# One operand of VectorE's two-tensor operations from a PSUM bank, in a graph network's scatters, max pass and attention

## The chip, the cores and the metric

One core of one Trainium2 chip runs the kernel. The metric is the device time of one execution in microseconds, as the median of several runs; less is better.

## The reference

Four graph layers, each added to its input and layer-normed, on 12,500 nodes of 128 features and 200,000 edges. Cut to what matters here (`seg` is a sum or maximum over all edges with the same key):

```python
# L0 (sage): the maximum over the edges of each src node
agg = segment_max(H[dst], src)
x = layernorm(x + concat([H, where(deg > 0, agg, 0)]) @ W.T + b)

# L1 (attention, two layers of 4 heads x 32)
h = (x @ W).reshape(n, HEADS, HID)
e = leaky_relu(a_l[src] + a_r[dst], 0.2) * ew[:, None]
ex = exp(e - segment_max(e, dst)[dst])
out = segment_sum(h[src] * (ex / segment_sum(ex, dst)[dst])[:, :, None], dst) + b

# L2 (mlp): gather h2[dst], two small matmuls per edge, segment_sum by src
# L3 (gcn): segment_sum(edge_weight * h3[dst], src)
```

## The kernel before

The kernel first sorts the edges by node: it counts the keys, and then two scatters (`build_place`, prefixes `pls` and `pld`, 1563 chunks of 128 edges each) compute each edge's slot and write its record there. After that every edge pass walks 1664 chunks of 128 edges: GpSimd gathers the rows of a chunk with one indirect DMA, VectorE builds a one-hot matrix by comparing a row of counting numbers with the chunk's keys, TensorE multiplies by it, and VectorE adds the product to the accumulator in SBUF. The passes run one after the other: max (`mx`), attention twice (`ga`, `gb`), mlp (`ml`) and gcn (`gc`), with passes over the nodes between them. Units of four chunks go through rings of buffers, four deep in the scatters and the max pass and sixteen in attention; a scatter's ScalarE, VectorE and the load of a record wait until the scatter four units earlier has landed. The counting numbers lie in SBUF, as `T.iota1_f` and `T.iota_b`.

Of the kernel before, what the change touches and what calls it, by code (L numbers as in the profile page):

```python
# [23 lines left out]
P = 128  # L24
# [392 lines left out]
def build_place(nc, T, X, by_src):  # L417
# [13 lines left out]
    with ExitStack() as ctx:  # L431
# [4 lines left out]
        meta_ready, pool_step, m_in = S("meta_ready"), S("pool_step"), S("m_in")  # L436
        attr_in = [S(f"attr_in{k}") for k in range(4)]

        def sb(n, shape, dt):
            return ctx.enter_context(nc.sbuf_tensor(f"{name}_{n}", shape, dt))  # L440

        def pb(n):
            return ctx.enter_context(nc.psum_tensor(f"{name}_{n}", [P, 512], F32))
# [9 lines left out]
        table = [sb(f"table{k}", [P, NT], F32) for k in range(2)]  # L453
        ps_lo = [pb(f"ps_lo{k}") for k in range(2)]
        ps_key = [pb(f"ps_key{k}") for k in range(2)]
# [13 lines left out]
        with nc.Block() as block:  # L469
# [63 lines left out]
            @block.vector  # L533
            def _(dve):
                dve.sem_inc(rows_free, 2)
                dve.sem_inc(at_read, 2)

                def front(i, g, m):
                    k = g % 2
                    n = i * 4 + g  # L540

                    dve.wait_ge(table_at, i * ROWCH + (U * (g - 1) + 1 + BASE))
                    lo = meta[:, 4 * g:4 * g + m, bass.ds(i, 1), 2].squeeze(2)
                    hi = hicol[:, :].rearrange("p (b r) -> p b r", r=R)[:, 4 * g:4 * g + m, bass.ds(i, 1)].squeeze(2)
                    nc.vector.tensor_tensor(lo_hot[k][:, 0:m, :], repeat(T.iota1_f[:, :], m), spread(lo, P), ALU.is_equal)
                    nc.vector.tensor_tensor(hi_hot[k][:, 0:m, :], repeat(T.iota_b[:, 0:NT], m), spread(hi, NT), ALU.is_equal)
                    dve.wait_ge(rows_ready, n + 1)
                    nc.vector.tensor_scalar(lo_hot_t[k][:, 0:m * P], ps_lo[k][:, 0:m * P], T.part_f[:, 0:1], None,
                                            ALU.is_equal).then_inc(hot_ready, 1)
                    wait_again(dve, slots_ready, i * 4 + (g - 1))  # L550
                    for j in range(m):
                        ins = nc.vector.scalar_tensor_tensor(
                            out=same[k][:, j, :], in0=ps_key[k][:, j * P:(j + 1) * P],
                            scalar=col[:, :].rearrange("p (b r) -> p b r", r=R)[:, 4 * g + j, bass.ds(i, 1)],
                            in1=T.before[:, :], op0=ALU.is_equal, op1=ALU.mult, accum_out=rank[k][:, j:j + 1])
                    ins.then_inc(rows_free, 1)

                def back(i, g, m):
# [10 lines left out]
                        .then_inc(slots_ready, 1)  # L569

                front(0, 0, U)
                for g in range(4):
# [12 lines left out]
            def _(pe):  # L585
# [10 lines left out]
                def rows(i, g, m):  # L596

                    k = g % 2
                    pe.wait_ge(rows_free, i * 4 + (g + 1))
                    pick = T.ident_b[0:R, bass.ds(i, 1)].broadcast_to([R, P])  # L600
                    pick128 = T.ident128_b[0:R, bass.ds(i, 1)].broadcast_to([R, P])
                    a, b = g * U * P, (g * U + m) * P
                    nc.tensor.matmul(ps_lo[k][:, 0:m * P], pick, lo_b[:, a:b], start=True, stop=True)
                    nc.tensor.matmul(ps_key[k][:, 0:m * P], pick, lo_b[:, a:b], start=True, stop=False)
                    nc.tensor.matmul(ps_key[k][:, 0:m * P], pick128, hi_b[:, a:b], start=False, stop=True)\
                        .then_inc(rows_ready, 1)

                def unit(i, g, m):

# [3 lines left out]
                    for j in range(m):  # L613
                        if j:
                            count((j + 1) % 2, k, j - 1)
                        elif not (isinstance(i, int) and i == g == 0):
                            count((j + 1) % 2, 1 - k, U - 1)
                        count((j + 1) % 2, k, j).then_inc(table_at, 1)
                        pe.wait_ge(table_read, i * ROWCH + (U * g + j + 1))
                        if j == 0:  # L620
# [4 lines left out]
                for g in range(4):  # L625
                    rows((g + 1) // 4, (g + 1) % 4, U)
                    unit(0, g, U)
                with pe.Fori(1, EROWS) as i:
                    for g in range(4):
                        rows(i + (g + 1) // 4, (g + 1) % 4, U)  # L630
                        unit(i, g, U)
                for g in range(TAILU):
                    if g + 1 < TAILU:
                        rows(EROWS, g + 1, min(U, TAILCH - U * (g + 1)))
                    unit(EROWS, g, min(U, TAILCH - U * g))
        T.moves.close(lambda g, j: EROWS + (U * g + j < TAILCH))
# [119 lines left out]
def build_max_edges(nc, T, X):  # L756
# [5 lines left out]
    with ExitStack() as ctx:  # L762
        S = Sems(nc, ctx, "mx")
        idx_ready, turned, scanned, back, vals_ready = S("idx_ready"), S("turned"), S("scanned"), S("back"), S("vals_ready")
        hot_ready, picked, added, pool_step = S("hot_ready"), S("picked"), S("added"), S("pool_step")
        cleared, m_in = S("cleared"), S("m_in")
        reset_in = [S(f"reset_in{k}") for k in range(4)]

# [10 lines left out]
        hot = [sb(f"hot{k}", [P, U, P]) for k in range(2)]  # L779
        ps_x, ps_b, ps_n = ([pb(f"ps_{n}{k}") for k in range(2)] for n in "xbn")  # L780

        with nc.Block() as block:
# [20 lines left out]
            @block.vector  # L803
            def _(dve):
                nc.vector.memset(T.acc[:, :], 0.0).then_inc(cleared, 1)

# [16 lines left out]
                def unit(i, g):  # L823
                    if then := near(i, g, 3):
# [9 lines left out]
                    wait_again(dve, picked, n - 1)  # L834
                    nc.vector.tensor_tensor(hot[g % 2][:, :, :], repeat(T.iota1_f[:, :], U),
                                            spread(T.last_src[:, bass.ds(i * 4 * U + g * U, U)], P),
# [60 lines left out]
def build_gat(nc, T, X, name):  # L897


    with ExitStack() as ctx:  # L900
# [4 lines left out]
             "turned", "exped", "ex_copied", "scaled", "col_ready", "hx_ready", "summed", "added", "cleared", "waited",  # L905
             "spread_out", "pool_step", "part_at", "parted"))
        flags_in = [S(f"flags_in{k}") for k in range(2)]

# [11 lines left out]
        ar_left = [sb(f"ar_left{k}", [P, NT, HEADS]) for k in range(2)]  # L920
        dst_end = [sb(f"dst_end{k}", [P, U, HEADS]) for k in range(2)]
        z = [sb(f"z{k}", [P, HEADS, GB]) for k in range(2)]
# [15 lines left out]
        scale = [sb(f"scale{k}", [P, HEADS]) for k in range(2)]  # L938
        ps_t = [ctx.enter_context(nc.psum_tensor(f"{name}_ps_t{k}", [P, 2 * U * P], BF16)) for k in range(2)]
        ps_a, ps_c = pb("ps_a"), pb("ps_c")  # L940
# [25 lines left out]
        with nc.Block() as block:  # L966
# [37 lines left out]
            def _(dve):  # L1004
# [12 lines left out]
                def make_hot(i, s):  # L1017
                    wait_again(dve, summed, i * GS + (s + 1 - GS))
                    nc.vector.tensor_tensor(hot_b[s][:, :, :], repeat(T.iota1_f[:, :], U),
                                            spread(T.m_dst[:, bass.ds(chunk(i, s), U), 2], P), ALU.is_equal)\  # L1020
                        .then_inc(hot_ready, 1)

                def add_ends(i, s):

                    dve.wait_ge(ar_read, i * GS + (s + 1))
                    nc.vector.tensor_reduce(dst_end[s % 2][:, :, :], ps_a[:, 0:U * 3 * HEADS]
                                            .rearrange("p (u r h) -> p u h r", r=3, h=HEADS), AX.X, ALU.add)\
# [5 lines left out]
                                            rows[s][:, :, HID].rearrange("p (u h) -> p u h", h=HEADS),  # L1033
                                            dst_end[s % 2][:, :, :], ALU.add).then_inc(z_ready, 1)

# [71 lines left out]
                def weigh(i, s):  # L1107

                    k, c = s // BU, (s % BU) * U
                    dve.wait_ge(ex_copied, i * 2 + (k + 1))  # L1110
                    r = rows[s][:, :, 0:HID]
                    nc.vector.tensor_tensor(r, r, spread(ex[k][:, c:c + U, :].rearrange("p u h -> p (u h)"), HID), ALU.mult)\  # L1112
                        .then_inc(hx_ready, 1)
                found = []

                def add(i, s):
# [4 lines left out]
                    for j in range(U):  # L1121
                        wait_again(dve, added, i * (GS * U) + (U * s + j))
                        acc = T.acc[:, bass.ds(tiles[j] * ROW, ROW)]
                        if j == 0 and s % BU == 0:
# [9 lines left out]
                            .then_inc(added, 1)  # L1134

                make_hot(0, 0)
                make_hot(0, 1)
# [37 lines left out]
            def _(act):  # L1175
                def copy_hot(i, s):
                    act.wait_ge(hot_turned, i * GS + (s + 1))
                    wait_again(act, ar_read, i * GS + (s - 1))
                    nc.scalar.copy(hot_t[s % 2][:, :], ps_t[s % 2][:, 0:U * P]).then_inc(hot_copied, 1)

# [41 lines left out]
            def _(pe):  # L1222
                def turn_hot(i, s):
                    pe.wait_ge(hot_ready, i * GS + (s + 1))
                    wait_again(pe, hot_copied, i * GS + (s - 1))
                    for j in range(U):
                        ins = nc.tensor.transpose(ps_t[s % 2][:, j * P:(j + 1) * P], hot_b[s][:, j, :], T.ident_b[:, :])
                    ins.then_inc(hot_turned, 1)
# [993 lines left out]
```

## Time and profile before

| what | before |
|---|---|
| median of 3 runs | 17318.75 us (17306.3 to 17319.9) |
| the profiled execution's own time, its span | 17317.43 us, 17315.5 us |
| busy: PE, DVE, ACT, POOL | 11704.7, 11631.3, 3603.4, 11635.0 us |
| POOL, indirect DMAs of the attention's second layer (L976, `gb`) | 1664, mean 1011 ns, idle before them 515.7 us |
| DVE two-tensor operations with both inputs in SBUF, `ga`, 416 each | L1112 687 ns, L1019 685 ns, L1032 188 ns |
| the same, `mx`, 416 | L835 690 ns |
| the same, `pls`, 390 each | L545 694 ns, L546 562 ns |
| DVE, one input in PSUM: `pls` L562, 390; `ml` L1388, 416 | 562 ns; 687 ns |

No engine is busy for more than 68% of the span, but the span is a series of stages. A group's row gives the busy time, the mean of one instruction, and the idle time of the engine just before the group with what ended it. An idle time put down to "issue" is one in which the engine waited for nothing that the profile shows.

### The profile page before, as it was taken

How to read it: one execution, taken by the hardware profiler on the slowest of the kernel's cores; microseconds unless marked ns; L12 is line 12 of the kernel's file. 1: busy time of each engine (PE TensorE's matmuls, PEld its weight loads, DVE VectorE, ACT ScalarE, POOL GpSimd, SP SyncE). 2: the span in 40 equal slices, each digit the busy share in tenths (PEclk: the TensorE clock that was granted, in tenths of full speed). 3: DMA queues.
4: the chain of work that ended last, by engine and by line, in shares of the span. 5: the costliest groups of instructions: out<-in, count | busy, mean ns of one | idle time of the engine just before them, and what ended most of it. 6: DMA issues, size and time to landing. Idle time of an engine off the chain costs nothing. (4 is left out here: it accounts for less than half of the span.)

```text
span 17315.5 us, 300248 instructions
## 1 busy us (share of the span) xinstructions
PE 11704.7 (68%) x63207; PEld 9137.0 (53%) x63208; DVE 11631.3 (67%) x33998; ACT 3603.4 (21%) x9389; POOL 11635.0 (67%) x11616
## 2 busy tenths in 40 slices
PE   4777777777756666555555455554599999766665
PEld 2455555555535555444444444444488888533333
DVE  6877787877756666456666466666777777644445
ACT  0011121111111111122222222222344444300000
POOL 0177777777767777367777577775566666577776
PEclk9955555555567777655555555555799999755555
DMA  6033336000063333422222322223333333422223
GB/s 284 29 101 101 101 102 60 2 2 2 2 58 77 77 77 77 71 58 53 54 53 53 47 54 54 54 54 52 83 85 85 85 85 85 83 52 52 52 52 63
DMA packets 1351437, 1155.02 MB, mean 67 GB/s; under 512 B 549127, under 2 KB 1178695, under 8 KB 1337338
## 3 DMA queue, kind: packets, MB, share of 16 engines
q0 software_dynamic: 366272, 661.64, 17.9%
q1 hardware_dynamic: 931005, 483.17, 10.6%
q10 hardware_dynamic: 53792, 6.82, 0.8%
q14 instruction: 322, 2.64, 0.1%
q8 instruction: 46, 0.75, 0.0%
HBM read 871.26 MB, written 285.88 MB: 67 GB/s over the span
## 5 line engine op out<-in xcount | busy, mean ns | idle before, releaser
L512 POOL DMA_INDIRECT s_rec_src<-pls_rec,pls_slot x1563 | 1580.2, 1011 | 1237.1 <-ACT pls_rec L524 761.6
L1353 POOL DMA_INDIRECT ml_rows<-s_h2row,ml_idx x1664 | 1607.6, 966 | 972.0 <-DVE ml_idx L1372 573.9
L976 POOL DMA_INDIRECT ga_rows<-s_hrow,ga_idx x1664 | 1694.8, 1018 | 516.7 <-issue 465.6
L790 POOL DMA_INDIRECT mx_rows<-s_xpad,mx_idx x1664 | 1628.1, 978 | 605.8 <-issue 436.3
L976 POOL DMA_INDIRECT gb_rows<-s_hrow,gb_idx x1664 | 1682.2, 1011 | 515.7 <-issue 441.2
L1549 POOL DMA_INDIRECT gc_rows<-s_h3row,gc_idx x1664 | 1597.2, 960 | 559.4 <-issue 472.6
L512 POOL DMA_INDIRECT s_rec_dst<-pld_rec,pld_slot x1563 | 1571.9, 1006 | 496.3 <-issue 377.5
L1595 PE MATMUL gc_ps<-gc_rows,gc_hot 128*128 128x128 f32 x3328 | 1277.2, 497 | 872.2 <-DMA gc_rows<-s_h3row,gc_idx 469.9
L1595 PEld LDWEIGHTS gc_ps<-gc_rows,gc_hot 128*128 128x128 f32 x3328 | 832.0, 312 | 1317.3 <-DMA gc_rows<-s_h3row,gc_idx 897.7
L622 PE MATMUL pls_ps_at<-pls_table,pls_lo_hot_t 128*128 128x98 f32 x3126 | 1037.7, 448 | 457.6 <-ACT pls_table L530 456.6
L622 PE MATMUL pld_ps_at<-pld_table,pld_lo_hot_t 128*128 128x98 f32 x3126 | 1030.8, 446 | 462.5 <-ACT pld_table L530 461.1
L1285 PE MATMUL gb_ps<-gb_rows,gb_hot 128*128 128x132 f32 x3328 | 831.7, 427 | 486.1 <-DVE gb_rows L1112 302.6
L1285 PE MATMUL ga_ps<-ga_rows,ga_hot 128*128 128x132 f32 x3328 | 828.4, 425 | 481.5 <-DVE ga_rows L1112 300.2
L863 PE MATMUL mx_ps_x<-ident,mx_rows 128*128 128x128 f32 x1664 | 554.4, 382 | 844.4 <-DMA mx_rows<-s_xpad,mx_idx 838.5
L622 PEld LDWEIGHTS pls_ps_at<-pls_table,pls_lo_hot_t 128*128 128x128 f32 x3126 | 794.1, 312 | 543.0 <-ACT pls_table L530 540.3
L622 PEld LDWEIGHTS pld_ps_at<-pld_table,pld_lo_hot_t 128*128 128x128 f32 x3126 | 787.7, 310 | 547.7 <-ACT pld_table L530 544.7
L1285 PEld LDWEIGHTS gb_ps<-gb_rows,gb_hot 128*128 128x128 f32 x3328 | 718.2, 315 | 552.6 <-issue 255.0
L1285 PEld LDWEIGHTS ga_ps<-ga_rows,ga_hot 128*128 128x128 f32 x3328 | 715.0, 313 | 547.5 <-issue 241.2
L863 PEld LDWEIGHTS mx_ps_x<-ident,mx_rows 128*128 128x128 f32 x1664 | 291.7, 179 | 1081.8 <-DMA mx_rows<-s_xpad,mx_idx 1061.8
L1499 PE MATMUL ml_ps_f<-w,ml_hid 128*128 128x128 f32 x6656 | 853.5, 281 | 0.8 <-ACT ml_hid L1454 0.8
L1406 DVE TENSOR_TENSOR acc<-acc,ml_ps_s 128x128 f32 x1664 | 477.6, 287 | 505.2 <-PE ml_ps_s L1507 314.6
L1490 PE MATMUL ml_ps_h<-ml_sin,w 128*128 128x512 f32 x1664 | 805.2, 606 | 0.7 <-ACT ml_sin L1448 0.7
(437 smaller groups left out, 29072.9 us busy)
## 6 DMA issues: line engine op xcount, KB each, us to landing
s_rec_src<-hist_zeros SPq DMA_DIRECT2D x104, 1056.0 KB, 25.1
ml_attr<-s_rec_src SPq DMA_DIRECT2D x416, 256.0 KB
pls_rec<-in_edge_attr_dram SPq DMA_DIRECT2D x390, 256.0 KB
mx_reset<-s_reset_src SPq DMA_DIRECT2D x416, 128.0 KB, 3.0
mx_rows<-s_xpad,mx_idx POOLq DMA_INDIRECT x1664, 2.5
ga_rows<-s_hrow,ga_idx POOLq DMA_INDIRECT x1664, 2.6
gb_rows<-s_hrow,gb_idx POOLq DMA_INDIRECT x1664, 2.6
ml_rows<-s_h2row,ml_idx POOLq DMA_INDIRECT x1664, 2.5
```

Source lines behind the costliest of these rows:

```text
L512: pool.indirect_dma_start(target[:, :], bass.IndirectOffsetOnAxis(ap=slot[g][:, j:j + 1], axis=0), rec[g][:, j, :], None).then_inc(T.moves ...
L622: nc.tensor.matmul(ps_at[k][:, j * NT:(j + 1) * NT], lo_hot_t[k][:, j * P:(j + 1) * P], table[j % 2][:, :], start=True, stop=True).then_in ...
L790: pool.indirect_dma_start(rows[g][:, j, :], None, X.xpad[:, :], bass.IndirectOffsetOnAxis(ap=idx[g][:, j:j + 1], axis=0))\
L863: ins = nc.tensor.transpose(ps_x[g % 2][:, j * P:(j + 1) * P], rows[g][:, j, :], T.ident[:, :])
L976: pool.indirect_dma_start(rows[s][:, j * HEADS:(j + 1) * HEADS, :].rearrange("p h c -> p (h c)"), None, X.hrow[:, :], bass.IndirectOffsetO ...
L1285: ins = nc.tensor.matmul(ps[s % 2][j // 2][:, (j % 2) * ROW:(j % 2 + 1) * ROW], hot[s % 2][:, j, :], rows[s][:, j * HEADS:(j + 1) * HEADS, ...
L1353: pool.indirect_dma_start(rows[g][:, j, :], None, X.h2row[:, :], bass.IndirectOffsetOnAxis(ap=idx[g][:, j:j + 1], axis=0))\
L1406: nc.vector.tensor_tensor(to, to, ps_s[:, j * D:(j + 1) * D], ALU.add).then_inc(added, 1)
L1490: nc.tensor.matmul(ps_h[h][:, :], T.w1[:, h * P:(h + 1) * P], sin[:, :], start=True, stop=True)\
L1499: ins = nc.tensor.matmul(part, hid[h][:, j * P:(j + 1) * P], T.w2[:, h, :], start=(h == 0), stop=(h == 1))
L1549: pool.indirect_dma_start(rows[g][:, j, :], None, X.h3row[:, :], bass.IndirectOffsetOnAxis(ap=idx[g][:, j:j + 1], axis=0))\
L1595: ins = nc.tensor.matmul(ps[g % 2][:, j * D:(j + 1) * D], hot[g % 2][:, j, :], rows[g][:, j, :], start=True, stop=True)
```

## The change

In each of the three builders a PSUM tensor that only VectorE writes and reads gets a copy of the counting numbers, and the comparisons read it there. In attention it also holds the sums of the end terms (`dst_end`) and a copy of the exponentials, made once in eight units, which `weigh` multiplies with. To free the bank, `ps_lo` of the scatters and `ps_t` of attention have one buffer instead of two, and in the scatters TensorE does the matmuls of the next unit's rows after the second count of a unit instead of before the unit.

```diff
@@ build_place
-        ps_lo = [pb(f"ps_lo{k}") for k in range(2)]
+        ps_lo = pb("ps_lo")
+        counts = pb("counts")
+                nc.vector.tensor_copy(counts[:, 0:P], T.iota1_f[:, :]).then_inc(counts_set, 1)
+                nc.vector.tensor_copy(counts[:, P:P + NT], T.iota_b[:, 0:NT]).then_inc(counts_set, 1)
...
-                    nc.vector.tensor_tensor(lo_hot[k][:, 0:m, :], repeat(T.iota1_f[:, :], m), spread(lo, P), ALU.is_equal)
-                    nc.vector.tensor_tensor(hi_hot[k][:, 0:m, :], repeat(T.iota_b[:, 0:NT], m), spread(hi, NT), ALU.is_equal)
+                    nc.vector.tensor_tensor(lo_hot[k][:, 0:m, :], repeat(counts[:, 0:P], m), spread(lo, P), ALU.is_equal)
+                    nc.vector.tensor_tensor(hi_hot[k][:, 0:m, :], repeat(counts[:, P:P + NT], m), spread(hi, NT), ALU.is_equal)
...
                     pe.wait_ge(rows_free, i * 4 + (g + 1))
+                    wait_again(pe, hot_ready, i * 4 + g)
...
                         count((j + 1) % 2, k, j).then_inc(table_at, 1)
+                        if j == 1 and then:
+                            rows(*then)
...
-                        rows(i + (g + 1) // 4, (g + 1) % 4, U)
-                        unit(i, g, U)
+                        unit(i, g, U, (i + (g + 1) // 4, (g + 1) % 4, U))
@@ build_max_edges
-                    nc.vector.tensor_tensor(hot[g % 2][:, :, :], repeat(T.iota1_f[:, :], U),
+                    nc.vector.tensor_tensor(hot[g % 2][:, :, :], repeat(counts[:, 0:P], U),
                                             spread(T.last_src[:, bass.ds(i * 4 * U + g * U, U)], P),
                                             ALU.is_equal).then_inc(hot_ready, 1)
@@ build_gat
-        dst_end = [sb(f"dst_end{k}", [P, U, HEADS]) for k in range(2)]
-        ps_t = [ctx.enter_context(nc.psum_tensor(f"{name}_ps_t{k}", [P, 2 * U * P], BF16)) for k in range(2)]
+        ps_t = ctx.enter_context(nc.psum_tensor(f"{name}_ps_t", [P, 2 * U * P], BF16))
+        own = pb("own")
+        counts, ex_own, dst_end = own[:, 0:P], [own[:, (k + 1) * P:(k + 2) * P] for k in range(2)], \
+            [own[:, 3 * P + k * U * HEADS:3 * P + (k + 1) * U * HEADS].rearrange("p (u h) -> p u h", h=HEADS) for k in range(2)]
...
-                    nc.vector.tensor_tensor(hot_b[s][:, :, :], repeat(T.iota1_f[:, :], U),
+                    nc.vector.tensor_tensor(hot_b[s][:, :, :], repeat(counts, U),
...
-                    dve.wait_ge(ex_copied, i * 2 + (k + 1))
+                    if c == 0:
+                        dve.wait_ge(ex_copied, i * 2 + (k + 1))
+                        nc.vector.tensor_copy(ex_own[k], ex[k][:, :, :].rearrange("p c h -> p (c h)")).then_inc(ex_owned, 1)
+                        dve.wait_ge(ex_owned, i * 2 + (k + 1))
                     r = rows[s][:, :, 0:HID]
-                    nc.vector.tensor_tensor(r, r, spread(ex[k][:, c:c + U, :].rearrange("p u h -> p (u h)"), HID), ALU.mult)\
+                    nc.vector.tensor_tensor(r, r, spread(ex_own[k][:, c * HEADS:(c + U) * HEADS], HID), ALU.mult)\
                         .then_inc(hx_ready, 1)
...
-                    wait_again(pe, hot_copied, i * GS + (s - 1))
+                    wait_again(pe, hot_copied, i * GS + s)
```

## Rows read from the trace of the kernel before

**Rows 1.** The page's costliest groups: line, engine, operation, count, busy us, mean ns, idle.

```profile
L790 POOL DMA_INDIRECT mx_rows<-s_xpad,mx_idx x1664 | 1628.1, 978 | 605.8 <-issue 436.3
L976 POOL DMA_INDIRECT ga_rows<-s_hrow,ga_idx x1664 | 1694.8, 1018 | 516.7 <-issue 465.6
...
L512 POOL DMA_INDIRECT s_rec_dst<-pld_rec,pld_slot x1563 | 1571.9, 1006 | 496.3 <-issue 377.5
```

**Rows 2.** Groups by line, POOL alone, 1700 to 3300 us.

```profile
L512 POOL DMA_INDIRECT s_rec_src<-pls_rec,pls_slot x856 | 862.3, 1007 | 260.8 <-issue 243.7 <-DMA pls_rec<-in_edge_attr_dram 11.6 <-DVE pls_slot L568 5.2
```

**Rows 3.** Timeline of the first attention layer: start us, length us, engine, instruction.

```profile
9500.32 0.68 DVE L1112 TENSOR_TENSOR ga_rows<-ga_rows,ga_ex 128x512 f32<-128x512 f32 x1
...
9500.59 1.25 POOL L976 DMA_INDIRECT ga_rows<-s_hrow,ga_idx  x1 [0.30 <-issue]
...
9502.58 1.16 DVE L1133 TENSOR_TENSOR acc<-acc,ga_ps 128x132 f32 x3
...
9503.41 0.96 POOL L976 DMA_INDIRECT ga_rows<-s_hrow,ga_idx  x1 [0.30 <-issue]
```

More of the change, by code:

```diff
@@ L437, in build_place @@
         attr_in = [S(f"attr_in{k}") for k in range(4)]
+        counts_set = S("counts_set")
         def sb(n, shape, dt):
@@ L544, in front @@
                     hi = hicol[:, :].rearrange("p (b r) -> p b r", r=R)[:, 4 * g:4 * g + m, bass.ds(i, 1)].squeeze(2)
-                    nc.vector.tensor_tensor(lo_hot[k][:, 0:m, :], repeat(T.iota1_f[:, :], m), spread(lo, P), ALU.is_equal)
-                    nc.vector.tensor_tensor(hi_hot[k][:, 0:m, :], repeat(T.iota_b[:, 0:NT], m), spread(hi, NT), ALU.is_equal)
+                    nc.vector.tensor_tensor(lo_hot[k][:, 0:m, :], repeat(counts[:, 0:P], m), spread(lo, P), ALU.is_equal)
+                    nc.vector.tensor_tensor(hi_hot[k][:, 0:m, :], repeat(counts[:, P:P + NT], m), spread(hi, NT), ALU.is_equal)
                     dve.wait_ge(rows_ready, n + 1)
-                    nc.vector.tensor_scalar(lo_hot_t[k][:, 0:m * P], ps_lo[k][:, 0:m * P], T.part_f[:, 0:1], None,
+                    nc.vector.tensor_scalar(lo_hot_t[k][:, 0:m * P], ps_lo[:, 0:m * P], T.part_f[:, 0:1], None,
                                             ALU.is_equal).then_inc(hot_ready, 1)
@@ L569, in back @@
                         .then_inc(slots_ready, 1)
+                dve.wait_ge(counts_set, 2)
                 front(0, 0, U)
@@ L602, in rows @@
                     a, b = g * U * P, (g * U + m) * P
-                    nc.tensor.matmul(ps_lo[k][:, 0:m * P], pick, lo_b[:, a:b], start=True, stop=True)
+                    nc.tensor.matmul(ps_lo[:, 0:m * P], pick, lo_b[:, a:b], start=True, stop=True)
                     nc.tensor.matmul(ps_key[k][:, 0:m * P], pick, lo_b[:, a:b], start=True, stop=False)
@@ L606, in rows, with unit @@
                         .then_inc(rows_ready, 1)
-                def unit(i, g, m):
+                def unit(i, g, m, then=None):
                     k = g % 2
@@ L625, in _ @@
                 for g in range(4):
-                    rows((g + 1) // 4, (g + 1) % 4, U)
-                    unit(0, g, U)
+                    unit(0, g, U, ((g + 1) // 4, (g + 1) % 4, U))
                 with pe.Fori(1, EROWS) as i:
                     for g in range(4):
-                        rows(i + (g + 1) // 4, (g + 1) % 4, U)
-                        unit(i, g, U)
+                        unit(i, g, U, (i + (g + 1) // 4, (g + 1) % 4, U))
                 for g in range(TAILU):
-                    if g + 1 < TAILU:
-                        rows(EROWS, g + 1, min(U, TAILCH - U * (g + 1)))
-                    unit(EROWS, g, min(U, TAILCH - U * g))
+                    unit(EROWS, g, min(U, TAILCH - U * g),
+                         (EROWS, g + 1, min(U, TAILCH - U * (g + 1))) if g + 1 < TAILU else None)
         T.moves.close(lambda g, j: EROWS + (U * g + j < TAILCH))
@@ L766, in build_max_edges @@
         cleared, m_in = S("cleared"), S("m_in")
+        counts_set = S("counts_set")
         reset_in = [S(f"reset_in{k}") for k in range(4)]
@@ L780, in build_max_edges @@
         ps_x, ps_b, ps_n = ([pb(f"ps_{n}{k}") for k in range(2)] for n in "xbn")
+        counts = pb("counts")
         with nc.Block() as block:
@@ L804, in _ @@
             def _(dve):
+                nc.vector.tensor_copy(counts[:, 0:P], T.iota1_f[:, :]).then_inc(counts_set, 1)
+                dve.wait_ge(counts_set, 1)
                 nc.vector.memset(T.acc[:, :], 0.0).then_inc(cleared, 1)
@@ L906, in build_gat @@
              "spread_out", "pool_step", "part_at", "parted"))
+        counts_set, ex_owned = S("counts_set"), S("ex_owned")
         flags_in = [S(f"flags_in{k}") for k in range(2)]
@@ L1025, in add_ends @@
                     dve.wait_ge(ar_read, i * GS + (s + 1))
-                    nc.vector.tensor_reduce(dst_end[s % 2][:, :, :], ps_a[:, 0:U * 3 * HEADS]
+                    nc.vector.tensor_reduce(dst_end[s % 2], ps_a[:, 0:U * 3 * HEADS]
                                             .rearrange("p (u r h) -> p u h r", r=3, h=HEADS), AX.X, ALU.add)\
@@ L1033, in add_ends @@
                                             rows[s][:, :, HID].rearrange("p (u h) -> p u h", h=HEADS),
-                                            dst_end[s % 2][:, :, :], ALU.add).then_inc(z_ready, 1)
+                                            dst_end[s % 2], ALU.add).then_inc(z_ready, 1)
                 flat = "o h c -> o (h c)"
@@ L1134, in add @@
                             .then_inc(added, 1)
+                nc.vector.tensor_copy(counts, T.iota1_f[:, :]).then_inc(counts_set, 1)
+                dve.wait_ge(counts_set, 1)
                 make_hot(0, 0)
@@ L1178, in copy_hot @@
                     wait_again(act, ar_read, i * GS + (s - 1))
-                    nc.scalar.copy(hot_t[s % 2][:, :], ps_t[s % 2][:, 0:U * P]).then_inc(hot_copied, 1)
+                    nc.scalar.copy(hot_t[s % 2][:, :], ps_t[:, 0:U * P]).then_inc(hot_copied, 1)
                 def column(i, s):
@@ L1224, in turn_hot @@
                     pe.wait_ge(hot_ready, i * GS + (s + 1))
-                    wait_again(pe, hot_copied, i * GS + (s - 1))
+                    wait_again(pe, hot_copied, i * GS + s)
                     for j in range(U):
-                        ins = nc.tensor.transpose(ps_t[s % 2][:, j * P:(j + 1) * P], hot_b[s][:, j, :], T.ident_b[:, :])
+                        ins = nc.tensor.transpose(ps_t[:, j * P:(j + 1) * P], hot_b[s][:, j, :], T.ident_b[:, :])
                     ins.then_inc(hot_turned, 1)
```

## The prediction

> What bounds the stages that change is GpSimd's string of indirect DMAs. In attention 1664 of them take 1018 ns each with 516.7 us idle before them, 0.31 us a piece, hardly more than the fixed 0.30 us of issue [rows 1, 3]; the second scatter has 0.32 us [rows 1], and so has the first one in its steady part, 260.8 us over 856 [rows 2]. There everything else waits for GpSimd. The max pass is close to it, at 0.36 us [rows 1].
>
> The timeline shows what lengthens them. A DMA that starts 0.41 us before the end of L1112, which has both inputs in SBUF, takes 1.25 us; one that starts within the adds of L1133, with an input in PSUM, takes 0.96 [rows 3]. So 0.95 to 0.96 us is the floor, and the excess is waiting for VectorE's operations on two SBUF tensors. The change turns the frequent ones into PSUM forms, which are no slower: 687 and 562 ns against 690 and 562 in the table.
>
> The sum, with the floor at 950 ns for gathers and 957 for scatters: attention's first layer has 68 ns x 1664 = 113 us of excess, its second 61 ns, 101 us. About a fifth stays, from the batch's scans and products in SBUF, so 170 us go. The max pass gives 28 ns x 1664 = 47, say 40. The scatters give about 50 ns x 1563 each, 155 in all. VectorE is idle for long stretches of these units, so it should keep up. That is 365 us; I take off 10 for new waits on the single ps_lo and ps_t. The new copies are 52 a layer, about 10 us off the path.
>
> It would end slower if the single buffers tied TensorE, ScalarE and VectorE into one loop longer than GpSimd's new 5.0 us per unit: 0.4 us more than now on some 2000 units would put it at 18100 us.
>
> I predict 16965 us, 8 times in 10 between 16895 and 17060; faster 0.94, same 0.03, slower 0.03.

## The result, and the profile after

The kernel after takes 16924.14 us (median of 4 runs, 16915.68 to 16929.43), the kernel before 17314.88 us beside it: ratio 0.9774, 95% interval 0.9757 to 0.9791. That is 391 us less. The span of the profiled execution went from 17315.5 to 16920.0 us.

The page's costliest groups after, GpSimd's DMAs alone (the columns of [rows 1]):

```profile
L514 POOL DMA_INDIRECT s_rec_src<-pls_rec,pls_slot x1563 | 1497.2, 958 | 1237.0 <-DVE pls_slot L572 774.3
L1371 POOL DMA_INDIRECT ml_rows<-s_h2row,ml_idx x1664 | 1603.1, 963 | 977.3 <-DVE ml_idx L1390 579.4
L797 POOL DMA_INDIRECT mx_rows<-s_xpad,mx_idx x1664 | 1573.9, 946 | 608.8 <-issue 441.5
L1567 POOL DMA_INDIRECT gc_rows<-s_h3row,gc_idx x1664 | 1595.1, 959 | 562.5 <-issue 496.6
L989 POOL DMA_INDIRECT ga_rows<-s_hrow,ga_idx x1664 | 1594.2, 958 | 518.1 <-issue 455.6
L989 POOL DMA_INDIRECT gb_rows<-s_hrow,gb_idx x1664 | 1591.7, 957 | 517.8 <-issue 460.8
...
L514 POOL DMA_INDIRECT s_rec_dst<-pld_rec,pld_slot x1563 | 1497.2, 958 | 497.0 <-issue 458.2
```

| indirect DMAs of | mean before, after (ns) | busy before, after (us) | difference |
|---|---|---|---|
| first scatter | 1011, 958 | 1580.2, 1497.2 | -83.0 |
| second scatter | 1006, 958 | 1571.9, 1497.2 | -74.7 |
| max pass | 978, 946 | 1628.1, 1573.9 | -54.2 |
| attention, first layer | 1018, 958 | 1694.8, 1594.2 | -100.6 |
| attention, second layer | 1011, 957 | 1682.2, 1591.7 | -90.5 |
| mlp, gcn (not changed) | 966, 963; 960, 959 | 3204.8, 3198.2 | -6.6 |

The sum is -409.6 us; the idle time before these groups grew by 15.5 us in all, 8.4 of it in mlp and gcn, and the difference is the span's 395.5 us but for 1.4. So all of the gain stands in the length of GpSimd's instructions, and it stands where operands moved to PSUM.

VectorE's own operations hardly changed. These are its groups by line and shape, after:

```profile
L845 DVE TENSOR_TENSOR mx_hot<-mx_counts,last_src 128x512 f32<-128x512 f32 x416 | 284.5, 684 | 286.3 <-PE mx_ps_n L889 285.2
...
L1128 DVE TENSOR_TENSOR ga_rows<-ga_rows,ga_own 128x512 f32<-128x512 f32 x416 | 284.1, 683 | 7.1
...
L1032 DVE TENSOR_TENSOR ga_hot_b<-ga_own,m_dst 128x512 bf16<-128x512 f32 x416 | 283.6, 682 | 0.1
...
L550 DVE TENSOR_TENSOR pls_hi_hot<-pls_counts,shicol 128x392 bf16<-128x392 f32 x390 | 216.3, 555 | 0.0
```

They take 684, 683, 682 and 555 ns where they took 690, 687, 685 and 562. VectorE is busy for 11640.7 us (11631.3 before). What went away is seen in the timeline of attention after; [rows 3] has its counterpart:

```profile
9305.50 0.69 DVE L1128 TENSOR_TENSOR ga_rows<-ga_rows,ga_own 128x512 f32<-128x512 f32 x1
...
9305.60 0.95 POOL L989 DMA_INDIRECT ga_rows<-s_hrow,ga_idx  x1 [0.30 <-issue]
...
9311.77 0.42 DVE L1092 TENSOR_TENSOR_SCAN ga_back<-ga_ends,ga_fore 128x128 f32<-128x128 bf16 x1
9311.90 1.06 POOL L989 DMA_INDIRECT ga_rows<-s_hrow,ga_idx  x1 [0.30 <-issue]
```

The DMA at 9305.60 starts inside a multiplication that now has one input in PSUM, and takes 0.95 us. The one at 9311.90 starts inside a scan that still has both inputs in SBUF, and takes 1.06. Over the whole first attention layer, the 367 DMAs that started while the multiplication (L1112) or the comparison (L1019) was running, with more than 0.12 us of it still to go, took 1.192 us on average before. After, the 375 that met the same two operations (now L1128 and L1032) took 0.955 us, and none more than 0.967.

A part of attention's difference is two single DMAs. The first gather of each layer, before and after:

```profile
7436.85 14.14 POOL L976 DMA_INDIRECT ga_rows<-s_hrow,ga_idx  x1 [7.37 <-DVE ga_idx L1012]
...
7438.76 10.84 DVE L1015 MEMSET acc<- 128x12936 f32 x1 [2.64 <-issue]
...
7449.52 1.82 DVE L1019 TENSOR_TENSOR ga_hot_b<-iota_f,m_dst 128x512 bf16<-128x512 f32 x3
```

```profile
7228.30 0.98 POOL L989 DMA_INDIRECT ga_rows<-s_hrow,ga_idx  x1 [7.77 <-DVE ga_idx L1025]
...
7230.20 10.84 DVE L1028 MEMSET acc<- 128x12936 f32 x1 [2.64 <-issue]
```

Before, it lasted 14.14 us in the first layer and 14.16 in the second, through VectorE's clearing of the accumulator and into the comparisons behind it; after, 0.98 and 0.99. That is 26.3 us of attention's 191.1. It goes with where the operands lie: with all the structure of the change and the operands in SBUF it was still 13.68 and 13.69 us. With the operands in PSUM and one more comparison on two SBUF tensors behind each unit's own it was 0.98 and 0.99, so such an operation nearby isn't enough. How a DMA that starts before the clearing comes to wait through it isn't shown.

In the scatters the new order moved the waits, and the new ones cost nothing. The waits of 1700 to 3250 us, before, and after:

```profile
ACT pls_rec L524 <- DMA s_rec_src<-pls_rec,pls_slot: 619.9, 211, 3.7
...
DVE pls_hi_f L562 <- PE pls_ps_at L622: 157.5, 198, 3.1
```

```profile
ACT pls_rec L526 <- DMA s_rec_src<-pls_rec,pls_slot: 350.9, 203, 2.9
...
DVE pls_lo_hot_t L552 <- PE pls_ps_key L611: 129.4, 178, 1.6
```

VectorE now waits 129.4 us for TensorE's rows, where it waited 157.5 us for TensorE's product (`pls_ps_at`) before, a wait that is down to 1.9 us. ScalarE's wait for an old scatter to land, which is the slack of the whole loop against GpSimd, shrank from 2.9 to 1.7 us a time, but it is still there: GpSimd still sets the pace.

### The profile page after: what moved, and what is told of

The parts are those of the page before. It is cut to its first block and busy times, and to the rows that moved or that the text cites. A ratio compares the mean times of both kernels' runs of the same rounds, so it can differ in the third digit from the quotient of the medians.

```text
span 16920.0 us, 300796 instructions
## 1 busy us (share of the span) xinstructions
PE 11466.4 (68%) x63207; PEld 9102.1 (54%) x63208; DVE 11640.7 (69%) x34109; ACT 3603.8 (21%) x9389; POOL 11225.2 (66%) x11616
## 5 line engine op out<-in xcount | busy, mean ns | idle before, releaser
L514 POOL DMA_INDIRECT s_rec_src<-pls_rec,pls_slot x1563 | 1497.2, 958 | 1237.0 <-DVE pls_slot L572 774.3
L797 POOL DMA_INDIRECT mx_rows<-s_xpad,mx_idx x1664 | 1573.9, 946 | 608.8 <-issue 441.5
L989 POOL DMA_INDIRECT ga_rows<-s_hrow,ga_idx x1664 | 1594.2, 958 | 518.1 <-issue 455.6
L989 POOL DMA_INDIRECT gb_rows<-s_hrow,gb_idx x1664 | 1591.7, 957 | 517.8 <-issue 460.8
L514 POOL DMA_INDIRECT s_rec_dst<-pld_rec,pld_slot x1563 | 1497.2, 958 | 497.0 <-issue 458.2
L630 PE MATMUL pls_ps_at<-pls_table,pls_lo_hot_t 128*128 128x98 f32 x3126 | 986.9, 426 | 463.3 <-ACT pls_table L532 462.3
L630 PE MATMUL pld_ps_at<-pld_table,pld_lo_hot_t 128*128 128x98 f32 x3126 | 979.0, 423 | 468.3 <-ACT pld_table L532 465.9
L630 PEld LDWEIGHTS pls_ps_at<-pls_table,pls_lo_hot_t 128*128 128x128 f32 x3126 | 828.5, 308 | 679.3 <-ACT pls_table L532 595.9
```

Source lines behind the costliest of these rows:

```text
L514: pool.indirect_dma_start(target[:, :], bass.IndirectOffsetOnAxis(ap=slot[g][:, j:j + 1], axis=0), rec[g][:, j, :], None).then_inc(T.moves ...
L630: nc.tensor.matmul(ps_at[k][:, j * NT:(j + 1) * NT], lo_hot_t[k][:, j * P:(j + 1) * P], table[j % 2][:, :], start=True, stop=True).then_in ...
L797: pool.indirect_dma_start(rows[g][:, j, :], None, X.xpad[:, :], bass.IndirectOffsetOnAxis(ap=idx[g][:, j:j + 1], axis=0))\
L989: pool.indirect_dma_start(rows[s][:, j * HEADS:(j + 1) * HEADS, :].rearrange("p h c -> p (h c)"), None, X.hrow[:, :], bass.IndirectOffsetO ...
```

## Experiments

Theory A: a VectorE operation with two inputs in SBUF holds up a GpSimd DMA that starts while it runs. Rival B: the gain comes from the structure (TensorE's order, single buffers). Rival C: what counts is VectorE's busy time, not where the operand lies.

### All of the structure, the operands back in SBUF

```diff
-        counts = pb("counts")
+        counts = sb("counts", [P, 512])
...
-        own = pb("own")
+        own = sb("own", [P, 512])
```

> The kernel after, with the tensors for the counting numbers, the exponentials' copy and dst_end put in SBUF instead of PSUM; the single ps_lo and ps_t, TensorE's new order and the added copies stay. Theory A (an operation of VectorE with two SBUF inputs holds up a GpSimd DMA that starts meanwhile): the DMAs go back to about 1006 ns in the scatters, 978 in the max pass and 1015 in attention, and the time to 17300 to 17330 us. Rival B (the gain is from TensorE's order and the single buffers): the DMAs stay near 958 ns and the time near 16924 us. A split of the gain between A and B would show as a time between the two.

Measured: 17273.96 us against 17317.13 us of the kernel before, ratio 0.9975 (0.9965 to 0.9984). GpSimd's groups by line:

```profile
L989 POOL DMA_INDIRECT ga_rows<-s_hrow,ga_idx x1664 | 1680.9, 1010 | 515.5 <-issue 454.4 <-PE ga_ps L1303 46.4 <-DVE ga_idx L1025 14.7
...
L797 POOL DMA_INDIRECT mx_rows<-s_xpad,mx_idx x1664 | 1634.8, 982 | 605.7 <-issue 435.3 <-DVE mx_idx L819 153.1 <-PE mx_ps_x L873 17.2
...
L514 POOL DMA_INDIRECT s_rec_dst<-pld_rec,pld_slot x1563 | 1563.8, 1001 | 496.6 <-issue 458.7 <-ACT pld_rec L526 35.7 <-DVE pld_slot L572 2.1
```

The bank alone is worth 350 us of the 391 (17274 against 16924). B falls as the main cause, but 43 us (27 to 61 by the interval) do come with the structure even with all operands in SBUF, which A alone didn't expect: it had the time at 17300 us or more. The profiled execution was the slowest of the ten, 17296.7 us, so its rows show only half of these 43 us. TensorE's granted clock doesn't carry the gain: it was 0.663 to 0.669 in this run and 0.669 to 0.671 in the kernel after, 350 us apart.

### One more comparison in the max pass and attention, both inputs in SBUF

```diff
+                    wait_again(dve, extra, n)
+                    nc.vector.tensor_tensor(spare[:, :, :], repeat(T.iota1_f[:, :], U),
+                                            spread(T.last_src[:, bass.ds(i * 4 * U + g * U, U)], P),
+                                            ALU.is_equal).then_inc(extra, 1)
```

(The same in attention's `make_hot`, with `T.m_dst`.)

> The kernel after, with one more comparison of VectorE (128x512, bf16 out into a spare tile that nobody reads) in each unit of the max pass and of both attention layers, both of its inputs in SBUF. The result doesn't use it. Theory A: the max pass's DMAs go from 946 to about 978 ns (one such operation a unit cost 32 ns there), attention's from 958 by 26 to 30 ns to about 986, so 54 + 2 x 46 = about 145 us more than 16924, 17070 us (17030 to 17100). Rival C (what counts is how busy VectorE is, or how much it touches SBUF, not two SBUF inputs): the same rise here as in the run with the PSUM input.

Measured: 17212.8 us, 289 us over the kernel after.

```profile
L798 POOL DMA_INDIRECT mx_rows<-s_xpad,mx_idx x1664 | 1643.1, 987 | 611.9 <-issue 451.8 <-DVE mx_idx L820 150.4 <-PE mx_ps_x L878 9.7
L995 POOL DMA_INDIRECT gb_rows<-s_hrow,gb_idx x1664 | 1614.5, 970 | 616.5 <-issue 463.8 <-PE gb_ps L1314 134.9 <-DVE gb_idx L1031 17.8
L995 POOL DMA_INDIRECT ga_rows<-s_hrow,ga_idx x1664 | 1610.5, 968 | 621.6 <-issue 471.6 <-PE ga_ps L1314 132.9 <-DVE ga_idx L1031 17.2
```

### The same comparison, one input in PSUM

```diff
-                    nc.vector.tensor_tensor(spare[:, :, :], repeat(T.iota1_f[:, :], U),
+                    nc.vector.tensor_tensor(spare[:, :, :], repeat(counts[:, 0:P], U),
```

> The same extra comparison, the same shape and output, with the counting numbers read from VectorE's PSUM bank. Theory A: DMAs stay at 946 ns in the max pass and 958 in attention, and the time stays within 20 us of 16924. Rival C: DMAs lengthen and the time rises as much as in the run with both inputs in SBUF, by about 145 us.

(The same in attention.) Measured: 17153.38 us, 229 us over the kernel after.

```profile
L995 POOL DMA_INDIRECT gb_rows<-s_hrow,gb_idx x1664 | 1594.6, 958 | 631.3 <-issue 462.3 <-PE gb_ps L1314 151.5 <-DVE gb_idx L1031 17.5
...
L995 POOL DMA_INDIRECT ga_rows<-s_hrow,ga_idx x1664 | 1590.6, 956 | 633.5 <-issue 467.4 <-PE ga_ps L1314 149.5 <-DVE ga_idx L1031 16.6
L798 POOL DMA_INDIRECT mx_rows<-s_xpad,mx_idx x1664 | 1573.2, 945 | 616.7 <-issue 447.5 <-DVE mx_idx L820 154.0 <-PE mx_ps_x L878 15.3
```

Both expectations of the time were missed, and for the same reason: in attention a second price appears, VectorE's time itself. The idle time before the gathers rose from 518.1 and 517.8 us to 633.5 and 631.3 with the PSUM input, about 115 us a layer, and to 621.6 and 616.5 with two SBUF inputs, mostly as a wait for TensorE (`ga_ps`) to free a buffer of rows. The timeline of the run with the PSUM input shows where:

```profile
9303.42 0.48 DVE L1102 TENSOR_TENSOR_SCAN ga_fore<-ga_resets,ga_carry,ga_ps_c 128x128 f32<-128x128 bf16 x1
...
9304.39 0.69 DVE L1139 TENSOR_TENSOR ga_rows<-ga_rows,ga_own 128x512 f32<-128x512 f32 x1
9305.00 0.68 DVE L1038 TENSOR_TENSOR ga_hot_b<-ga_own,m_dst 128x512 bf16<-128x512 f32 x1
...
9305.60 0.68 DVE L1043 TENSOR_TENSOR ga_spare<-ga_own,m_dst 128x512 bf16<-128x512 f32 x1
...
9308.21 0.95 POOL L995 DMA_INDIRECT ga_rows<-s_hrow,ga_idx  x1 [2.16 <-PE ga_ps L1314]
...
9311.34 0.69 DVE L1139 TENSOR_TENSOR ga_rows<-ga_rows,ga_own 128x512 f32<-128x512 f32 x1
```

From one weighing (L1139) to the next pass 6.95 us, where GpSimd's four DMAs take 4 x 1.26 = 5.04. In these units VectorE also has the scans of the softmax, and it is busy for 5.25 us of the 6.95, more than GpSimd needs. After its first DMA of this layer GpSimd waited longer than 1 us 64 times, 123 us together; in the kernel after it did so twice. In the DMA lengths A holds in direction: they rose to 987, 968 and 970 ns with two SBUF inputs and stayed at 945, 956 and 958 with one, though attention's fell short of the 986 expected. The two runs are 59 us apart, which C alone doesn't give, but most of either rise is VectorE's time in attention, so the next two runs leave attention alone.

### The extra comparison in the max pass alone: both inputs in SBUF, and one in PSUM

> The kernel after, with one more comparison of VectorE (128x512, into a spare tile that nobody reads) in each unit of the max pass alone, both inputs in SBUF. Theory A: as in the run that had it in attention too, the max pass's DMAs take 982 to 990 ns instead of 946 and the idle time before them stays near 610 us, so the time rises by 60 to 75 us over 16924, to 16990 us (16975 to 17005). Rival C (VectorE's added time is what costs): the same rise as in the run with the PSUM input.

> The same extra comparison in the max pass alone, with the counting numbers from PSUM. Theory A: the DMAs stay at 946 ns, the idle time before them grows by at most 10 us, and the time is 16924 to 16940 us, 50 us or more below the run with two SBUF inputs. Rival C: no difference between the two runs. Attention is left alone here, since there the extra VectorE time alone cost 115 us a layer.

Measured: 16978.45 us (16963.17 to 16983.02) with both inputs in SBUF and 16924.49 us (16921.03 to 16937.36) with one in PSUM. The groups, first of the run with two SBUF inputs:

```profile
L798 POOL DMA_INDIRECT mx_rows<-s_xpad,mx_idx x1664 | 1618.6, 973 | 611.3 <-issue 451.4 <-DVE mx_idx L820 151.6 <-PE mx_ps_x L878 8.3
```

```profile
L798 POOL DMA_INDIRECT mx_rows<-s_xpad,mx_idx x1664 | 1576.2, 947 | 615.1 <-issue 452.4 <-DVE mx_idx L820 156.1 <-PE mx_ps_x L878 6.7
```

The same 416 operations of 0.68 us cost 54 us of the kernel's time with two SBUF inputs and nothing that can be measured with one. C falls for the max pass. The timeline of the run with two SBUF inputs shows that the order decides:

```profile
6000.32 0.68 DVE L850 TENSOR_TENSOR mx_spare<-iota_f,last_src 128x512 bf16<-128x512 f32 x1
6000.39 1.43 POOL L798 DMA_INDIRECT mx_rows<-s_xpad,mx_idx  x1 [0.30 <-issue]
...
6011.36 0.94 POOL L798 DMA_INDIRECT mx_rows<-s_xpad,mx_idx  x1 [0.30 <-issue]
6011.70 0.68 DVE L850 TENSOR_TENSOR mx_spare<-iota_f,last_src 128x512 bf16<-128x512 f32 x1
```

A DMA that starts just after the comparison takes 1.43 us; one that has run for 0.34 us when the comparison starts takes 0.94, and the comparison isn't lengthened either. The whole pass bears this out: of the 285 DMAs in whose first 0.9 us the comparison began, none took more than 0.953 us. The DMA length, 973 ns, is below the 982 to 990 expected, and the 54 us below the 60 to 75: how often the two meet isn't fixed by their number. Here 137 DMAs took over 1.00 us; before the change, with as many comparisons on two SBUF tensors in this pass, 183 did.

### The scatters' new order alone, all operands in SBUF

```diff
-        ps_lo = [pb(f"ps_lo{k}") for k in range(2)]
+        ps_lo = pb("ps_lo")
...
                     pe.wait_ge(rows_free, i * 4 + (g + 1))
+                    wait_again(pe, hot_ready, i * 4 + g)
...
+                        if j == 1 and then:
+                            rows(*then)
```

> The kernel before, with only the scatters' single ps_lo and TensorE's order of the change; all operands of VectorE stay in SBUF, the max pass and attention are as before. With all the structure of the change and SBUF operands the time was 17274 us, 43 us below before. If that came from the scatters' order, this run shows 17275 us and the second scatter's DMAs near 1000 ns instead of 1006; if it came from attention (single ps_t, the exponentials' copy), this run stays at 17310 to 17320 us. The trace of that run puts 9 us in the scatters and 23 in attention, so I expect about 17305.

Measured: 17297.43 us against 17312.12 us, ratio 0.9992 (0.9982 to 1.0001): 15 us, not clear of none.

```profile
L512 POOL DMA_INDIRECT s_rec_src<-pls_rec,pls_slot x1563 | 1574.0, 1007 | 1238.2 <-DVE pls_slot L568 777.2 <-issue 446.0 <-DMA pls_rec<-in_edge_attr_dram 14.6
L512 POOL DMA_INDIRECT s_rec_dst<-pld_rec,pld_slot x1563 | 1558.8, 997 | 497.0 <-issue 462.2 <-ACT pld_rec L524 31.7 <-DVE pld_slot L568 3.0
```

The DMAs shortened by 4 and 9 ns and the waits before them are as before. So the part of the 43 us that lies in the scatters is again DMA length. It fits another timing of VectorE's operations against the DMA starts: in the second scatter 297 DMAs took over 1.00 us here as before, but 1.165 us on average instead of 1.201. What shifts the timing was argued, not tested, and the part in attention wasn't run by itself.

## Why the prediction was right

The main cause of the 391 us: GpSimd's indirect DMAs set the pace of the scatters, the max pass and attention, and a VectorE operation with both inputs in SBUF held up each DMA that started while it ran. With one operand of the frequent operations in PSUM the mean DMA of these passes fell from between 978 and 1018 ns to between 946 and 958 ns, 403 us over 8118 DMAs. With everything of the change kept but that operand back in SBUF, the kernel took 17274 us. On top of the change, one more comparison a unit in the max pass cost 54 us with both inputs in SBUF (16978 us) and nothing with one in PSUM (16924 us).

- That GpSimd is the bound where the change acts was right. Idle time before the DMAs stayed where it was (516.7 and 518.1 us before the first attention layer's, 1237.1 and 1237.0 before the first scatter's), while their busy time fell.
- The reading of two pairs in the timeline, 1.25 us for a DMA within an operation on two SBUF tensors and 0.96 within an add from PSUM, carried the forecast, and it was right. The stall is the rest of the VectorE operation less about 0.1 us: before, DMAs with 0.39 and 0.24 us of the operation left took 1.23 and 1.08. The Trainium skill, SBUF — State Buffer, "Who interferes with whom", says that a VectorE instruction with two SBUF inputs contends with a GpSimd instruction that reads SBUF, since its second input comes through the shared read interface; by that rule the indirect DMAs, which take their indices from SBUF, would be held up, and the trace of the run with the extra comparison in the max pass agrees: 1.43 us for a DMA that started just after it, against 0.95. The Trainium skill, SBUF — State Buffer, "Summary: rules for kernel authors", says that with two SBUF inputs and a GpSimd operation that reads SBUF, the second one to issue blocks fully until the first finishes. The other way round, with the DMA first, that doesn't show here for the whole DMA: in the same run a comparison with two SBUF inputs that started 0.34 us into a DMA took its usual 0.68 us, and those that started together with a DMA took at most 0.756.
- That the PSUM forms would be no slower was right: 684, 683 and 555 ns after 690, 687 and 562.
- The scatters were put at 155 us; their DMAs lost 157.7. One reading beside that sum was off: the idle time before the first scatter's DMAs in its steady part was said to be 0.32 us each, as in the second, and is 0.30 (260.8 us over 856), which makes the case that GpSimd sets the pace a little stronger.
- Attention was put at 170 us, with a fifth of the excess left over for the scans and products that stay in SBUF. It was 191 us, with means of 958 and 957 ns, so that of the 214 us by which these DMAs exceeded 950 ns each, 23 stayed and not 44. But 26 us of the excess that was read as stalls in the loop were one DMA at the start of each layer, 14.14 and 14.16 us long before and 0.98 and 0.99 after. All the others together gave 165 us. That the sum came so near is in part luck: the prediction took the mean for a measure of the stalls in the loop, and what held these two DMAs stays open; with the operands back in SBUF they took 13.68 and 13.69 us.
- The max pass was put at 40 us, from a floor of 950 ns and a discount on it. The mean went to 946, and 54 us were gained.
- Ten us were taken off for waits on the single buffers. New waits exist (VectorE for TensorE's rows, 129.4 us in 1550 us of scatter, in place of 157.5 us for another of TensorE's results), but none reached GpSimd: the idle time before the scatters' DMAs is 1237.0 and 497.0 us after 1237.1 and 496.3.
- Summed up, 355 us were expected and the spans differ by 395: 21 more from attention, 14 from the max pass, 10 from the waits that weren't, 3 from the scatters and 7 from shorter DMAs in the passes that weren't changed, less 15.5 us of longer idle time.
- What the prediction didn't see: the new order and single buffers have a small gain of their own while the operands are in SBUF, 43 us, through somewhat shorter DMAs. It can't be added to the rest, since in the kernel after there are few stalls left to shift; whether anything of it is left there is open, because the freed bank is what the operands need.
- The feared loop of TensorE, ScalarE and VectorE longer than GpSimd's 5.04 us per unit didn't form in the scatters: ScalarE still waits 1.7 us a time for GpSimd's scatters. In attention it is near. With one more VectorE operation of 0.68 us a unit GpSimd waited about 115 us more in each layer with one input in PSUM and about 100 with both in SBUF.

## What to carry to other kernels

Where GpSimd's indirect DMAs come without a gap, look at the spread of their lengths and at what VectorE is doing when the long ones start; if it is operations on two SBUF tensors, one constant or small operand kept in PSUM takes the stall away at no cost in VectorE's time. The price of an operation is then how often it is running when a DMA starts, and how much of it is left, not its length alone. Before VectorE is given more work in such a loop, compare its longest unit, not its mean load, with GpSimd's.

## What the runs showed of the hardware

- An indirect DMA of 128 rows takes 0.94 to 0.96 us of GpSimd and 0.30 us more to the next. It is stretched when a VectorE operation on two SBUF tensors is already running as it starts. With the extra comparison in the max pass, the 132 DMAs that started more than 0.08 us into it and more than 0.15 us before its end finished 0.82 us after that end on average, and none took less than 0.97 us. Of the 285 in whose first 0.9 us it began, none took more than 0.953 us.
- The other way round the hold is short. In the same run 57 of these comparisons began within 0.045 us of the start of a DMA that wasn't stretched; they took up to 0.756 us, and all ended 0.721 to 0.725 us after the DMA's start. Begun later within a DMA, they took at most 0.684 us. With one input in PSUM the 42 that met a DMA's start took 0.678 to 0.681 us.
- What VectorE does with one SBUF input didn't stretch it: the 381 DMAs of the max pass after that started while the scan ran, which has one tensor in SBUF and the other in PSUM, took 0.946 us on average and at most 0.962.
- A comparison from float32 numbers in PSUM takes as long as one from bfloat16 numbers in SBUF: 555 and 562 ns for 128x392 with a bfloat16 result.
- In the second attention layer after, VectorE was busy for 479 of the 700 us from 9700 (68%), and a further operation of 0.68 us a unit already cost GpSimd time, as the work of a batch falls into a few units.
